# Softmax weights divided by their sums inside TensorE's transposes, and the router of a mixture of experts worked out batch by batch during cross-attention

### Which function is being tuned?

```python
# self-attention (layer 4)
probs = jax.nn.softmax(scores / TEMP, axis=-1)
...
out = jnp.einsum('bhqk,bhkd->bhqd', probs, v)
# cross-attention (layer 5)
scores = jnp.einsum('bqhd,bkhd->bhqk', q * SCALE, k)
attn = jax.nn.softmax(scores, axis=-1)
out = jnp.einsum('bhqk,bhkd->bqhd', attn, v).reshape(B, SQ, INNER)
...
# experts (layer 6)
x = hidden_states.reshape(-1, H)
logits = x @ W_router
expert_idx = jnp.argmax(logits, axis=-1)
h = jnp.einsum('th,ehi->tei', x, W1) + b1
h = jax.nn.gelu(h, approximate=False)
onehot = jax.nn.one_hot(expert_idx, E, dtype=x.dtype)
intermediate = jnp.einsum('te,tei->ti', onehot, h)
y = intermediate @ Wo + bo + x
```

### What was edited?

Instead of scaling the exponentials, VectorE multiplies the identity matrix by the inverse sums, which gives four diagonal matrices for each pair of heads, and TensorE multiplies the exponentials with these, so that the transpose and the scaling are one product. It is no longer written as a transpose but as a matmul.

In cross-attention VectorE computes the router's logits of each batch but the last, once the following batch is under way, as products of a token's row with each expert's weights and sums of them. For that the weights are written to DRAM expert by expert and read back into every partition. Batches 0 to 3 and 4 to 5 are routed as groups within cross-attention, with a count per expert carried over, and their 12 tiles are scattered from there. Batch 6 and 7 form the last group. Only batch 7's logits are still computed on TensorE.

```diff
+        r_tri = sb("r_tri", [P, P], BF16)
+        r_oneb = sb("r_oneb", [P, P], BF16)
+        r_lg = sb("r_lg", [P, NTILE, NE])
+        r_oh = sb("r_oh", [P, NTILE, NE], BF16)
+        r_mx = sb("r_mx", [P, 2, NTILE])
+        r_tot = sb("r_tot", [P, 5, NE, 8])
+        r_run = sb("r_run", [P, NE])
+        r_posf = sb("r_posf", [P, NTILE])
+        r_quo = sb("r_quo", [P, NE, BLKS])
+        r_base = sb("r_base", [P, NE])
+        r_xw = w_1[:, 2:4, :].rearrange("p h (e d) -> p h e d", e=NE)
+        r_w = w_1[:, 4, :].rearrange("p (e d) -> p e d", e=NE)
...
+        GROUPS = ((0, 4), (4, 6), (6, 8))
+        RANKS = {("ranks", 0): 6, ("ranks", 1): 7}
...
         X_MID = {3: "xt", 4: ("q", 0), 5: ("q", 1), 6: ("q", 2), 7: ("q", 3)}
+        X_LATE = {**{p: [(key, 1, 7)] for p, key in X_MID.items()}, 0: [(("ranks", 0), 0, 7)], 1: [("out", -1, 7)]}
+        X_LATE[4] = X_LATE[4] + [(("ranks", 1), 0, 7)]
...
+            sp.wait_ge(in_b3, 16 * 2)
+            for e in range(NE):
+                sp.dma_start(wr_dram[e].rearrange("k p -> p k"), w_r[:, :, e], allow_slow_non_contiguous=True).then_inc(r_wrow, 16)
...
+            sp.wait_ge(r_wrow, 16 * NE)
+            sp.dma_start(r_w.rearrange("p e d -> p (e d)"),
+                         wr_dram.rearrange("e k p -> (e k p)").rearrange("(o n) -> o n", o=1).broadcast_to([P, NE * D])).then_inc(r_wrow, 16)
...
-            for b in range(0, B, 2):
-                act.wait_ge(lg_xT[0], b // 2 + 1)
-                act.activation(w["xT"][:, 0].rearrange("p k c -> p (k c)"), banks[4][:, :], ACT.Copy).then_inc(lg_seen[0], 1)
+            act.wait_ge(lg_xT, 1)
+            act.activation(w["xT"][:, :, :].rearrange("p k c -> p (k c)"), banks[4][:, :], ACT.Copy).then_inc(lg_seen, 1)
             act.preload_act_table_set("gelu_and_others")
...
                     link(dve.reciprocal(w["rr"][:, n2, :], w["sm"][:, n2, :]))
-                    for n in heads(p):
-                        for h in range(2):
-                            lo, hi = widths[h]
-                            ins = dve.tensor_scalar(w["e"][:, n % 4, lo:hi], w["e"][:, n % 4, lo:hi], w["rr"][:, n, h:h + 1],
-                                                    None, ALU.mult)
-                        ins.then_inc(s_norm, 1)
+                    slots = slice(2 * p % 4, 2 * p % 4 + 2)
+                    dve.tensor_tensor(w["dg"][:, slots].rearrange("p n h q -> p (n h) q"),
+                                      ident[:, :].rearrange("p (o q) -> p o q", o=1).broadcast_to([P, 4, P]),
+                                      w["rr"][:, n2, :].rearrange("p n (h o) -> p (n h) o", o=1).broadcast_to([P, 4, P]),
+                                      ALU.mult).then_inc(s_norm, 2)
                     if p + 2 < NP:
                         top(b, p + 2)
                     elif not last:
@@ -1669,6 +1687,66 @@
...
             pl, w, widths, s_max, s_norm = plan_x, x_b, ((0, S), (S, 2 * S)), x_max, x_norm
+            def route_setup():
+                own.did(dve.tensor_scalar(r_tri[:, :], causal[:, :], 0.0, None, ALU.is_lt))
+                own.did(dve.memset(r_oneb[:, :], 1.0))
+                own.did(dve.memset(r_run[:, :], 0.0))
+                for e in range(NE):
+                    own.did(dve.memset(r_base[:, e:e + 1], float(e * T)))
+                for q in range(BLKS):
+                    own.did(dve.memset(r_quo[:, :, q:q + 1], float(q * S)))
+                own.wait()
+            def logits(b, k):
+                h = k // 2
+                if k % 2:
+                    link(dve.tensor_reduce(r_lg[:, 2 * b.index + h, :], r_xw[:, h], AX.X, ALU.add))
+                else:
+                    if (b.index, h) == (0, 0):
+                        dve.wait_ge(r_wrow, 16 * (NE + 1))
+                    row_of = tile(b, h).rearrange("p (o d) -> p o d", o=1).broadcast_to([P, NE, D])
+                    link(dve.tensor_tensor(r_xw[:, h], row_of, r_w, ALU.mult))
+            def choose(g):
+                i0, i1 = 2 * GROUPS[g][0], 2 * GROUPS[g][1]
+                n = i1 - i0
+                lg, mx = r_lg[:, i0:i1, :], r_mx[:, :, i0:i1]
+                wide = lambda ap: ap.rearrange("p (i o) -> p i o", o=1).broadcast_to([P, n, NE])
+                link(dve.tensor_reduce(mx[:, 0, :], lg, AX.X, ALU.max))
+                link(dve.tensor_tensor(lg, lg, wide(mx[:, 0, :]), ALU.is_ge))
+                link(dve.tensor_tensor(lg, lg, prio[:, 0:1, :].broadcast_to([P, n, NE]), ALU.mult))
+                link(dve.tensor_reduce(mx[:, 1, :], lg, AX.X, ALU.max))
+                own.did(dve.tensor_tensor(r_oh[:, i0:i1, :], lg, wide(mx[:, 1, :]), ALU.is_ge))
+                own.wait()
+                dve.sem_inc(m_oh, 1)
+            def positions(g, freed):
+                i0, i1 = 2 * GROUPS[g][0], 2 * GROUPS[g][1]
+                n = i1 - i0
+                tot, inc, past, pre, rank = (r_tot[:, j, :, 0:n] for j in range(5))
+                turned = lambda ap: ap.rearrange("p (i e) -> p e i", e=NE)
+                own.did(dve.tensor_copy(pre, turned(banks[7][:, 0:n * NE])))
+                own.did(dve.tensor_copy(tot, turned(banks[7][:, n * NE:2 * n * NE])))
+                own.wait()
+                if freed:
+                    dve.sem_inc(b_free[7], 1)
+                for e in range(NE):
+                    own.did(dve.tensor_tensor_scan(inc[:, e], ones[:, 0:n], tot[:, e], 0.0, ALU.mult, ALU.add))
+                own.did(dve.tensor_tensor(pre, pre, tot, ALU.subtract))
+                own.wait()
+                wide = lambda ap: ap.rearrange("p (e o) -> p e o", o=1).broadcast_to([P, NE, n])
+                own.did(dve.tensor_tensor(past, inc, wide(r_run[:, :]), ALU.add))
+                own.did(dve.tensor_tensor(pre, pre, wide(r_base[:, :]), ALU.add))
+                own.wait()
+                own.did(dve.tensor_copy(r_run[:, :], past[:, :, n - 1]))
+                link(dve.tensor_tensor(rank, past, pre, ALU.add))
+                link(dve.tensor_tensor(rank, rank, r_oh[:, i0:i1, :].rearrange("p i e -> p e i"), ALU.mult))
+                link(dve.tensor_reduce(r_posf[:, i0:i1], rank.rearrange("p e i -> p i e"), AX.X, ALU.add))
+                own.did(dve.tensor_copy(pos_u[:, i0:i1], r_posf[:, i0:i1]))
+                own.wait()
+                dve.sem_inc(m_pos, 1)
             def maxima(n):
                 return [(banks[n % 4][:, :].rearrange("p (h c) -> p h c", h=2), w["nm"][:, n, :])]
...
@@ -1688,6 +1766,23 @@
                             att_sum(prev, "x1", tg[:, :])
                         if (when, p) == ("late", 5):
                             norm_end("x1", prev, both(prev), halves(resb))
+                    if first and (when, p) == ("early", 7):
+                        route_setup()
+                    piece = {("late", 6): 0, ("mid", 7): 1, ("late", 7): 2}.get((when, p))
+                    if piece is not None and not first:
+                        logits(prev, piece)
+                    if (when, p) == ("mid", 1) and b.index >= 2:
+                        logits(b.near(-2), 3)
+                    if (when, p, b.index) == ("early", 5, 5):
+                        choose(0)
+                    if (when, p, b.index) == ("mid", 0, 6):
+                        pl.wait_full(dve, ("ranks", 0), b)
+                        positions(0, True)
+                    if (when, p, b.index) == ("early", 3, 7):
+                        choose(1)
+                    if (when, p, b.index) == ("mid", 4, 7):
+                        pl.wait_full(dve, ("ranks", 1), b)
+                        positions(1, True)
                 attention(b, last, beside)
...
             over_batches(dve, x_body, own, per=60)
+            logits(Batch(B - 2), 3)
             att_bias(b7, "b_out2")
...
             dve.wait_ge(lg_done, 1)
-            link(dve.tensor_copy(w["lg"][:, :, :].rearrange("p i e -> p (i e)"), banks[6][:, 0:NTILE * NE]))
-            link(dve.tensor_reduce(w["mx"][:, 0, :], w["lg"][:, :, :], AX.X, ALU.max))
-            link(dve.tensor_tensor(w["lg"][:, :, :], w["lg"][:, :, :], wide(w["mx"][:, 0, :]), ALU.is_ge))
-            link(dve.tensor_tensor(w["lg"][:, :, :], w["lg"][:, :, :], prio[:, 0:1, :].broadcast_to([P, NTILE, NE]), ALU.mult))
-            link(dve.tensor_reduce(w["mx"][:, 1, :], w["lg"][:, :, :], AX.X, ALU.max))
-            own.did(dve.tensor_tensor(w["oh"][:, :, :], w["lg"][:, :, :], wide(w["mx"][:, 1, :]), ALU.is_ge))
+            link(dve.tensor_copy(r_lg[:, 2 * (B - 1):2 * B, :].rearrange("p i e -> p (i e)"), banks[6][:, 0:2 * NE]))
+            choose(2)
+            dve.wait_ge(m_rank, 1)
+            positions(2, False)
+            own.did(dve.tensor_tensor(w["more"][:, :, :], r_run[:, :].rearrange("p (e o) -> p e o", o=1).broadcast_to([P, NE, BLKS]),
+                                      r_quo[:, :, :], ALU.is_gt))
             own.wait()
-            dve.sem_inc(m_oh, 1)
-
-            dve.wait_ge(m_rank, 1)
```

(128 more changed lines are left out.)

### What did one profiled run look like?

One profiled execution on the slowest core, in us unless ns is written; L12 is line 12 of the kernel. 1 busy time (PEld: TensorE's weight loads), 2 busy tenths in 40 slices (PEclk: granted clock), 3 DMA queues, 4 the chain that ended last, 5 costly groups with the idle time before them and its releaser, 6 DMA issues. The chain is left out here.

```text
span 1961.4 us, 37402 instructions
## 1 busy us (share of the span) xinstructions
PE 1690.5 (86%) x13074; PEld 1089.6 (56%) x13103; DVE 1464.9 (75%) x4137; ACT 953.2 (49%) x3228; POOL 362.7 (18%) x301
## 2 busy tenths in 40 slices
PE   6998899989999788796665999997899999856995
PEld 2334466636664444474333666664576766656884
DVE  5997799779986999566895787877577777722776
ACT  3563466435653455124784565564566566502221
POOL 0663055305550455000000000000000000011111
PEclk9998999989999899856786897888899999967998
DMA  6442143222331122102910000000011111014330
GB/s 225 114 138 92 46 113 103 69 56 85 107 88 30 50 62 48 45 34 78 224 71 1 1 2 2 1 2 1 22 44 54 55 44 44 1 41 116 101 118 9
DMA packets 78986, 124.28 MB, mean 63 GB/s; under 512 B 17422, under 2 KB 49551, under 8 KB 75216
## 3 DMA queue, kind: packets, MB, share of 16 engines
q1 hardware_dynamic: 76976, 117.68, 20.6%
q0 software_dynamic: 1824, 4.21, 0.6%
HBM read 89.31 MB, written 31.24 MB: 61 GB/s over the span
## 5 line engine op out<-in xcount | busy, mean ns | idle before, releaser
L1815 POOL TENSOR_TENSOR scan_out<-scan_out,bc 128x512 f32<-128x512 f32 x256 | 324.7, 1269 | 458.3 <-DVE gs L1281 369.3
L1326 DVE TENSOR_TENSOR_SCAN scan_out<-gbank,dbx 128x512 f32<-128x512 f32 x256 | 313.2, 1223 | 18.6 <-ACT dbx L776 1.3
L1953 PE MATMUL ybank<-scan_out,ident 128*128 128x512 f32 x512 | 292.8, 654 | 21.1 <-POOL scan_out L1815 20.6
L1914 PE MATMUL cbank<-gs,a_part 128*128 128x8 f16 x5120 | 169.3, 167 | 13.8 <-DVE gs L1313 12.0
L772 ACT ACTIVATE gbank<-ee,a_coef 128x504 f32<-128x504 f32 x256 | 173.5, 678 | 8.3 <-DVE scan_out L1326 2.4
L1285 DVE TENSOR_TENSOR dbx<-um,bc 128x504 f32<-128x504 f32 x256 | 170.9, 667 | 1.1 <-ACT dbx L776 1.0
L1834 POOL DMA_INDIRECT xs_dram<-x_row,pos_u x16 | 15.7, 980 | 837.6 <-DVEq L1752 833.0
L1914 PEld LDWEIGHTS cbank<-gs,a_part 128*128 128x128 bf16 x5120 | 149.8, 98 | 19.0 <-DVE gs L1313 12.7
L806 ACT ACTIVATE s_cur<-cbank 128x16 f32<-128x16 f32 x256 | 46.8, 183 | 207.9 <-PE cbank L1914 207.9
L1953 PEld LDWEIGHTS ybank<-scan_out,ident 128*128 128x128 f32 x512 | 78.3, 192 | 102.4 <-POOL scan_out L1815 89.1
L1907 PEld LDWEIGHTS cbank<-pparts,identb 128*128 128x128 bf16 x768 | 53.4, 103 | 145.6 <-ACT v_stage L790 76.5
(11 more groups left out here) (288 smaller groups left out, 3521.4 us busy)
## 6 DMA issues: line engine op xcount, KB each, us to landing
bc<-bcd SPq DMA_DIRECT2D x64, 512.0 KB, 4.9
w<-in_w SPq DMA_DIRECT2D x11, 1024.0 KB, 4.9
xs_dram<-no_row SPq DMA_DIRECT2D x1, 8995.0 KB, 56.2
kT_dram<-x_row SPq DMA_DIRECT2D x32, 256.0 KB, 5.1
v_dram<-v_stage SPq DMA_DIRECT2D x32, 256.0 KB, 4.8
x_kT<-kT_dram SPq DMA_DIRECT2D x8, 1024.0 KB, 4.8
x_v<-v_dram SPq DMA_DIRECT2D x8, 1024.0 KB, 4.9
v_ctx<-in_ctxT SPq DMA_DIRECT2D x32, 128.0 KB, 4.9
```

What stands on the lines that cost most here:

```text
L1326: dve.tensor_tensor_scan(hh[:, u % 2].rearrange("p b t -> p (b t)"), gbank[u % 2][:, :], dbx[:, u % 2].rearrange("p b t -> p (b t)"), 0.0, ...
L1815: pool.tensor_tensor(hc[:, u % 2, :], hh[:, u % 2].rearrange("p b t -> p (b t)"), bc[:, u // 4, 1, :], ALU.mult).then_inc(hc_ready, 1)
L1914: ins = pe.matmul(cbank[u % 2][:, m * B:(m + 1) * B], a_parts[a][:, k, m * P:(m + 1) * P], gs2[:, g, k * B:(k + 1) * B], start=False, stop ...
L1953: pe.matmul(ybank[u % 4][:, :], ident[:, :], hc[:, u % 2, :], start=False, stop=True, skip_group_check=True).then_inc(hc_used, 1)
```

### What were the times without the change?

| | before |
|---|---|
| median of 3 runs (lowest, highest) | 1966.39 us (1962.31, 1967.43) |
| the profiled execution: its time, its span | 1963.19 us, 1961.4 us |
| TensorE, VectorE, ScalarE, GpSimd busy | 1690.5, 1464.9, 953.2, 362.7 us |
| scalings of the exponentials, cross-attention (L1579), 128x256 | 256 x 349 ns, 73.1 us busy |
| transposes of weights, TensorE: self-attention (L2169), cross-attention (L2253) | 384 and 512, 64.9 and 71.3 us busy |
| maxima, cross-attention (L1565), 128x512 | 128 x 684 ns |
| scatters (L1834) | 16 x 980 ns |
| granted TensorE clock, self-attention (1150 to 1300 us) | 0.86, 0.90, 0.84 in stretches of 50 us |
| granted TensorE clock, cross-attention (1400 to 1700 us) | 1.00 |
| granted TensorE clock, router (1730 to 1760 us) | 0.50 |

### Did it help?

The kernel now needs 3.8% more time.

The changed kernel took 2035.43 us (median of 4 runs, 2034.38 to 2040.28), against 1964.35 us for the kernel before beside it. The ratio is 1.0381, with a 95% interval of 1.0344 to 1.0419. The change is slower by 71 us. The profiled execution took 2034.64 us and its span is 2032.9 us, 71.5 us above the span of before.

What follows compares the result with a forecast made beforehand. TensorE was taken to set the pace in cross-attention (48.7 us busy of 50), with the serial router and sixteen scatters behind it. 1966 - 31 (router, scatters) + 4 (logits' pieces) - 5 (clock) = 1934 us, range 1912 to 1953.

Steps and rivals of the forecast that it cites:

- a true matmul of 128 columns should cost TensorE the same: In attention, loading the weights seemed to be the price, so a matmul replacing a transpose was to add no TensorE time.
- The slow case: A 128-column float32 matmul costs 40 ns more than a transpose, 36 us, all logits' pieces delay TensorE: 1975 us; chance 0.05.
- the logits' pieces: In cross-attention, some 28 VectorE pieces of about 1.4 us, 39 us, standing before maxima that TensorE waits for; charged 4 us.
- Router and scatters: Behind cross-attention, routing only the last batch saves 16 us and twelve fewer scatters 16 more; 31 of these 32 kept.
- Up to the first scatter: From the first router transpose to the first scatter, 25.5 us were to become about 9.5, saving 16.
- The twelve scatters fewer: In the tail, twelve of sixteen scatters go, at 1.33 us each, saving 16 us.
- VectorE's relief: In cross-attention, four scalings of 1.14 us become one product of about 0.74, 26 us less over 64 pairs on VectorE.
- no new wait: In attention, the first head's weights become ready at about the old moment, so TensorE's waiting stays as it was.
- a higher clock in self-attention: Matmuls might hold the granted clock above 0.84 to 0.90, up to 25 us less; one chance in four, counted as 5 us.

### Why was the prediction wrong?

**Main cause.** The forecast was 1934 us, a gain; the changed kernel took 2035.43 us against 1964.35. The slowdown comes from writing the transposes as true float32 matmuls. Each is two instructions on TensorE instead of one, 1792 for 896 over both attentions: where the code issues 512 products in cross-attention, the trace has 512 instructions before and 1024 after. They raise its busy time from 71.3 to 133.0 us in cross-attention and from 64.9 to 107.7 in self-attention, on the engine that sets the pace. Self-attention became 25.3 us longer and cross-attention 74.6. With only this operation turned back into a transpose, and all else of the change kept (the division left out), the kernel took 1957.83 us instead of 2035.43. With only the diagonals and matmuls put into the kernel before it took 2050.98 us, 89 more than the 1962.06 of before beside it.

**The step that failed: "a true matmul of 128 columns should cost TensorE the same".** The prediction set eight transposes in 1.04 us beside "eight matmuls of one column" in 1.05 us, took the loading of weights as the price of both, and so put the cost of the new matmuls at nothing. But the count in such a row is of instructions. That row was a batch's gate in self-attention, the product of 2 halves of the tokens with 2 tiles of features: 4 products, 8 instructions. The group's total says it without any experiment: 8 batches times 4 products make 32, and the trace of before has 64.

```profile
L1852 PE MATMUL gbank<-w_ent,a_xnT 128*128 128x1 f32 x64 | 8.4, 253 | 1.0 <-ACTq L1021 1.0
```

So the two rows had shown a price of 130 ns for one transpose and 262 ns for one float32 product. The transposes' own group had said one each: 8 batches, 16 heads and 4 pieces make 512, and x512 it was. For 896 products the difference measured by busy time was 104.5 us, 117 ns each. The slow case, to which the prediction gave one chance in twenty, had named 40 ns each with no row behind it: right in kind, a third of the size. Priced from the two rows it would have been an estimated 132 ns each, 118 us. Its 1975 us also held the logits' pieces at 4 us, though it spoke of all of them delaying TensorE; with the 39 us at which they were put it would have been 2010.

The Trainium skill, TensorE: Matmul & The Clock Gate, Terms, says that a transpose mode makes float32 four times faster. Here the transposes took 139 ns busy against 260 for a float32 product of the same size, so 1.9 times; the measurement decides.

**Router and scatters: right in sum, with misses that partly cancel.** 31 us were forecast and 28.3 measured, from the last pair of heads to the first expert block. Up to the first scatter 16 us were forecast and 17.9 saved (25.5 to 7.6 us). The twelve scatters fewer were to save 16 and saved 12.0: the first expert block was loaded 6.3 us after the last of the 4 scatters, where it had been 2.7 us after the last of 16. The batch's end ahead of the router took 1.7 us longer. Why the last scatter landed later was not isolated.

**The router's work in cross-attention: right in kind, too small.** 4 us were charged for the logits' pieces. The whole of the router's work there cost 14.6 us beside the matmuls (390.0 us for cross-attention against 375.4 with the router left at the end) and 23.1 us beside the transposes (338.5 against 315.4). The 28 pieces took 33.9 us of VectorE and are the largest part of it; no run has them without the rest. In the kernel with transposes and scalings TensorE's waits for scaled exponentials rose from 10.8 to 23.8 us, and the granted clock in cross-attention fell from 1.00 to 0.96. So of the 28 us that the router gives, this takes back most: with the old transposes and the new router the kernel took 1952.47 us against 1962.06, a ratio of 0.9975 (0.994 to 1.0009). How much of the 23.1 us is waiting and how much clock was not separated.

**VectorE's relief: no gain of the whole.** In cross-attention the 1.14 us of scalings became 0.69 us per pair, close to the 0.74 forecast, and the prediction credited no time to it, as it is saved on an engine that does not set the pace. With the diagonals and the old transposes the kernel (1957.83 us) was no faster than with scalings and old transposes (1952.47): cross-attention was 5.1 us shorter, but self-attention 15.2 us longer at a granted clock of 0.86 against 0.90. The forecast that it brings no new wait was nearly right: with only the diagonals and matmuls put into the kernel before, TensorE's waits rose from 10.8 to 12.2 us in cross-attention and from 21.5 to 25.1 in self-attention.

**The clock: higher with matmuls, and outweighed.** One chance in four was given to a higher clock in self-attention. In like stretches, one profiled execution each, it was 0.87 before, 0.90 with transposes and scalings put back, 0.86 with only the transposes put back, and 0.95 in both kernels with matmuls. The Trainium skill, TensorE: Matmul & The Clock Gate, Part 4, says that transposes do not count as busy in the same way. The clock of self-attention fits this, but a matmul also brings a second instruction, and the runs do not part the two; cross-attention, with 512 transposes, ran at 1.00 before. The group of transposes in self-attention grew by 42.8 us busy while the stage grew by 25.3; that the clock made up the rest was argued, not isolated. The stage also moves by itself: with transposes it took from 276.5 to 291.7 us in three kernels.

### What carries over to other kernels?

Before pricing an operation from a row, divide the count in the row by the number of products that the code issues: a float32 matmul stood as two instructions here and a float32 transpose as one. Folding a scaling into a transpose is a trade of VectorE's time for TensorE's; where TensorE is busy 96% of the stage and VectorE 75%, it runs the wrong way. Work moved out of a serial tail into a full stage has to be charged for the waits that it makes there: 34 us of pieces on the second-busiest engine, with the short operations that go with them, cost 15 to 23 us of cross-attention.

### What did the runs show of the hardware?

Within the transposes' group of cross-attention one instruction on 128 columns cost 139 ns as a float32 transpose and 130 ns as half of a float32 product; it is the number of instructions that differs. The granted clock in self-attention was 0.86 to 0.90 in three kernels with transposes and 0.95 in two with matmuls, at a like busy share of TensorE (92 to 93%), in one profiled execution of each. Executions of one kernel also differ: those of the kernel before ran from 1945.46 us at a mean clock of 0.907 to 1967.64 us at 0.894.
